# Queries and keys of an attention in two scaled 16-bit parts

**Profiler page.** How to read it: one execution, slowest core, us unless ns; L and a number is a source line. 1 busy time by engine, 2 the same in 40 slices (tenths; PEclk the granted TensorE clock), 3 DMA queues, 4 the chain that set the end, 5 groups by cost and what they waited for, 6 DMA issues and landing times. The chain is left out here.

```text
span 3154.7 us, 56524 instructions
## 1 busy us (share of the span) xinstructions
PE 3023.4 (96%) x19008; PEld 2478.3 (79%) x19008; DVE 2008.5 (64%) x3978; ACT 1055.7 (33%) x1697; POOL 1276.8 (40%) x638
## 2 busy tenths in 40 slices
PE   6999999999999999999699999999969999999997
PEld 4888888887889989989477777777757878878886
DVE  5666666664434434434467777777747888888887
ACT  3222222222212222221088888888850000000000
POOL 2333333332222222222278888888851222222221
PEclk8999999999999999999799999999989999999998
DMA  7666666658333333333577777777882211211210
GB/s 274 223 220 220 217 223 214 229 207 334 126 120 120 126 120 120 127 125 94 157 164 175 179 180 176 178 181 176 191 290 112 68 66 62 71 67 60 73 67 34
DMA packets 271131, 486.26 MB, mean 154 GB/s; under 512 B 85072, under 2 KB 151248, under 8 KB 270800
## 3 DMA queue, kind: packets, MB, share of 16 engines
q1 hardware_dynamic: 194848, 417.73, 43.9%
q10 hardware_dynamic: 71600, 50.87, 5.1%
q0 software_dynamic: 4608, 16.78, 1.4%
HBM read 317.01 MB, written 168.03 MB: 154 GB/s over the span
## 5 line engine op out<-in xcount | busy, mean ns | idle before, releaser
L1038 POOL TENSOR_TENSOR at_w_lo<-at_w_full,at_w_hi 128x1152 f16<-128x1152 f32 x256 | 625.4, 2447 | 158.5 <-ACT at_w_hi L1023 156.6
L1019 ACT ACTIVATE at_w_full<-at_ps_s 128x512 f32<-128x512 f32 (+3 forms) x768 | 358.5, 484 | 151.8 <-PE at_ps_s L1099 125.1
L1072 PE MATMUL at_ps_m<-at_k_twice,at_q_split 128*128 128x512 f32 (+2 forms) x768 | 329.0, 432 | 15.0 <-DMA at_k_twice<-k_hi_d 14.6
L1510 DVE SCALAR_TENSOR_TENSOR ff_vx<-ff_h_x,ff_w 128x1024 bf16<-128x1024 f32 x256 | 315.3, 1232 | 4.5
L1121 PE MATMUL at_ps_o<-at_v_parts,at_w_hi 128*128 128x130 f16 x2304 | 304.5, 221 | 0.0
L1023 ACT ACTIVATE at_w_hi<-at_w_full 128x1152 f16<-128x1152 f32 x256 | 298.1, 1165 | 8.1
L1167 DVE CUSTOM_DVE_ANT_0 at_masked<-at_ps_m,at_mask_q 128x384 bf16<-128x384 f32 (+3 forms) x512 | 261.9, 521 | 53.4 <-PE at_ps_m L1072 31.1
L1119 PE MATMUL at_ps_o<-at_v_parts,at_w_lo 128*128 128x65 f16 x2304 | 285.9, 194 | 2.4 <-POOL at_w_lo L1038 2.4
L1088 PE MATMUL at_ps_s<-at_q_split,at_k_twice 128*128 128x512 f32 (+2 forms) x768 | 278.1, 362 | 3.0 <-ACT at_w_full L1019 2.1
L490 POOL TENSOR_TENSOR kv_ck_lo<-kv_w_raw,kv_ck_hi 128x1024 fp32r<-128x1024 f32 x64 | 155.3, 2427 | 305.7 <-ACT kv_ck_hi L357 230.1
L71 PE MATMUL pr_ps_q<-pr_xt_hi,fr_w_hi 128*128 128x256 f32 x960 | 272.8, 284 | 4.8 <-DMA fr_w_lo<-w_lo_d 3.9
(11 more groups left out here) (172 smaller groups left out, 7686.2 us busy)
## 6 DMA issues: line engine op xcount, KB each, us to landing
fr_xt_raw<-in_x_t SPq DMA_DIRECT2D x64, 512.0 KB, 5.2
at_k_twice<-k_hi_d SPq DMA_DIRECT2D x128, 256.0 KB, 5.3
v_parts_d<-kv_cv_parts SPq DMA_DIRECT2D x32, 520.0 KB, 3.2
at_v_parts<-v_parts_d SPq DMA_DIRECT2D x64, 260.0 KB, 2.7
w_hi_d<-kv_ck_hi SPq DMA_DIRECT2D x32, 512.0 KB, 2.6
w_lo_d<-kv_ck_lo SPq DMA_DIRECT2D x32, 512.0 KB, 2.7
kv_w_raw<-in_ctx_t SPq DMA_DIRECT2D x32, 512.0 KB, 4.6
kv_w_raw<-in_ctx_v SPq DMA_DIRECT2D x32, 512.0 KB, 5.4
```

The costliest lines, as they stand in the source:

```text
L1019: act.activation(w_full[:, p, at + start:at + last], ps_s[slot % 2][:, start - first:last - first], ACT.Exp, scale=DH ** -0.5).then_inc(w_ ...
L1038: pool.tensor_tensor(w_lo[:, p, :], w_full[:, p, :], w_hi[:, p, :], ALU.subtract).then_inc(w_lo_ready, 1)
L1072: mm = pe.matmul(out[:, 0:last - first], q_split[:, a, i * P:(i + 1) * P], k_twice[:, a, first:last], start=True, stop=True)
L1510: dve.scalar_tensor_tensor(out=product, in0=h, scalar=0.0, in1=w2[:, k, :], op0=ALU.max, op1=ALU.mult, accum_out=logits[:, k:k + 1]).then_ ...
```

**Old kernel.**

| what | value |
|---|---|
| time, median of 3 (lowest, highest) | 3154.43 us (3152.01, 3154.66) |
| profiled execution, its own time | 3156.4 us |
| its span, mean granted TensorE clock | 3154.7 us, 0.981 |

**Computes.**

```python
Q, K, V = split(x @ W_in.T + b_in, 3)          # first layer, linear attention
Q, K = rope(Q), rope(K)                        # first half of the columns
A = sum_over_tokens(K / max(norm(K), 1e-12) * V)
x = layernorm(x + (A * Q) @ W_out.T + b_out + x)

q, k, v = heads(x), heads(ctx), heads(ctx)     # second layer, causal attention, scale 1/8
x = layernorm(x + softmax(causal(q @ k.T / 8)) @ v)

h = relu(x @ W1 + b1)                          # third layer, soft mixture of experts
x = layernorm(x + sum_k softmax(h @ W2 + b2)[k] * (U[k] @ (V[k] @ x)))
```

**Patch.** The attention's queries and keys are kept as a high and a low part in float16 instead of 32-bit words. Queries are scaled by 2^10, keys by a power of their head's largest value; the exponential takes the scale back and adds the constant shift from two one-column tiles. Row maxima go into two rows of float16. The low part of the keys is made by VectorE instead of GpSimd, after the scale is known. Weight rows have a raw buffer of their own. The spreading matmul's operands are now of type float32r, and the junk output of the squares lies in PSUM. Cut to its core:

```diff
-                def rows(m):
-                    act.wait_ge(ck_loaded, 16 * m + 16)
-                    act.wait_ge(ck_hi_stored, 16 * m + 16)
-                    act.activation(ck_hi[:, :], ck_raw, ACT.Copy).then_inc(ck_hi_ready, 1)
+                def weights(n):
+                    act.wait_ge(wr_loaded, 16 * n + 16)
+                    act.wait_ge(ck_lo_ready, n * 2 + 1)
+                    act.wait_ge(ck_hi_stored, 32 * n + 16)
+                    act.activation(ck_hi[:, :], wr_raw[:, :], ACT.Copy).then_inc(ck_hi_ready, 1)
+                def keys(t):
+                    act.wait_ge(scale_ready, t + 1)
+                    act.wait_ge(ck_lo_ready, t * 2 + 2)
+                    act.wait_ge(ck_hi_stored, 32 * t + 32)
+                    act.activation(keys_hi16, ck_raw, ACT.Copy, scale=key_scale[:, 0:1]).then_inc(ck_hi_ready, 1)
...
-        channel_top, tops = shared.sb("kv_channel_top", [P, 1]), shared.sb("kv_tops", [P, P])
+        channel_top, tops = shared.sb("kv_channel_top", [P, 1]), shared.sb("kv_tops", [P, P], F32R)
...
+            wr_raw = c.sb("kv_wr_raw", [P, D])
+            ps_junk = c.ps("kv_ps_junk", [P, D])
...
-                pool.tensor_tensor(ck_lo[:, :], ck_raw, ck_hi[:, :], ALU.subtract).then_inc(ck_lo_ready, 1)
+                pool.tensor_tensor(ck_lo[:, :], wr_raw[:, :], ck_hi[:, :], ALU.subtract).then_inc(ck_lo_ready, 1)
...
+                def keys_lo(t):
+                    dve.wait_ge(ck_hi_ready, t * 2 + 2)
+                    dve.wait_ge(ck_lo_stored, 32 * t + 32)
+                    dve.scalar_tensor_tensor(out=keys_lo16, in0=ck_raw, scalar=key_scale[:, 0:1], in1=keys_hi16,
+                                             op0=ALU.mult, op1=ALU.subtract).then_inc(ck_lo_ready, 1)
...
                 for i in range(C):
                     if i == 1:
-                        store_hi(ROWS - 1, k_hi_d, TILES - 1)
+                        store_keys_hi(TILES - 1)
                     if i == 3:
-                        store_lo(ROWS - 1, k_lo_d, TILES - 1)
+                        store_keys_lo(TILES - 1)
...
-        q_split = c.sb("at_q_split", [P, AHEAD, S], F32R)
-        k_twice = c.sb("at_k_twice", [P, AHEAD, S], F32R)
-        q_shift = c.sb("at_q_shift", [P, 2, S], F32R)
-        k_rest = c.sb("at_k_rest", [P, 2, S], F32R)
+        q_split = c.sb("at_q_split", [P, AHEAD, S], F16)
+        k_twice = c.sb("at_k_twice", [P, AHEAD, S], F16)
+        q_shift = c.sb("at_q_shift", [P, 2, S], F16)
+        k_rest = c.sb("at_k_rest", [P, 2, S], F16)
...
-                                       ACT.Exp, scale=DH ** -0.5).then_inc(w_full_ready, 1)
+                                       ACT.Exp, bias=shift[:, 0:1], scale=head_unit[:, u:u + 1]).then_inc(w_full_ready, 1)
...
                 def period(h, before2, before, after, after2, after3):
+                    n, _, u, _, _ = h
+                    act.activation(head_unit[:, u:u + 1], unit_all[:, bass.ds(n, 1)], ACT.Copy).then_inc(unit_copied, 1)
+                    act.wait_ge(unit_copied, n + 1)
                     for p in range(STEPS):
-                        weights(h[0], p)
+                        weights(n, u, p)
...
-                    dve.tensor_scalar(minus_max[:, u, :], ps_t, -1.0, SHIFT, ALU.mult, ALU.add).then_inc(t_read, 1)
+                    dve.tensor_scalar(minus_max[:, u, 0, :], ps_t, -2.0 ** -ROW_LOG2, None, ALU.mult).then_inc(shift_chain, 1)
+                    dve.wait_ge(shift_chain, n + 1)
+                    dve.scalar_tensor_tensor(out=minus_max[:, u, 1, :], in0=ps_t, scalar=-2.0 ** -ROW_LOG2,
+                                             in1=minus_max[:, u, 0, :], op0=ALU.mult, op1=ALU.subtract).then_inc(t_read, 1)
```

More of the change, by code:

```diff
@@ L48 @@
 VCOLS = PARTS * VG
-TOP_LOG2 = 14
+TOP_LOG2 = 12
+X_LOG2 = 10
+ROW_LOG2 = 15
+KEY_MASKED = -1e38
 TOP_FLOOR = 1e-28
@@ L97, in stage_front @@
 def stage_front(nc, sems, a_all, unit_all, ident, x, x_t, w_in_t, b_in, rope_rows, ctx_t, ctx_v, w_out_t, b_q, b_out, rope_cols,
-                w1, v_t, u_t, k_hi_d, k_lo_d, w_hi_d, w_lo_d, v_parts_d, x1, x1_hi_t, x1_lo_t):
+                w1, v_t, u_t, k_d, w_hi_d, w_lo_d, v_parts_d, x1, x1_hi_t, x1_lo_t):
     with ExitStack() as stage:
@@ L116, in stage_front @@
         ones = shared.sb("kv_ones", [P, 1])
-        channel_top, tops = shared.sb("kv_channel_top", [P, 1]), shared.sb("kv_tops", [P, P])
-        all_ones = shared.sb("kv_all_ones", [P, P])
+        channel_top, tops = shared.sb("kv_channel_top", [P, 1]), shared.sb("kv_tops", [P, P], F32R)
+        all_ones = shared.sb("kv_all_ones", [P, P], F32R)
         head_tops, head_scale = shared.sb("kv_head_tops", [P, 2]), shared.sb("kv_head_scale", [P, 2])
+        key_scale = shared.sb("kv_key_scale", [P, 1])
         with ExitStack() as early:
@@ L125, in stage_front @@
             ck_hi, ck_lo = c.sb("kv_ck_hi", [P, S], F32R), c.sb("kv_ck_lo", [P, S], F32R)
+            keys_hi16, keys_lo16 = (t[:, :].bitcast(F16)[:, 0:S] for t in (ck_hi, ck_lo))
             xt_hi = c.sb("fr_xt_hi", [P, 2, C, P], F32R)
@@ L143, in stage_front @@
         block_lo = c.sb("pr_xt_lo", [P, 2, C, P], F32R)
-        cols = c.sb("pr_cols", [P, 2, D], F32R)
+        cols = c.sb("pr_cols", [P, 2, D], F16)
         rows = c.sb("pr_rows", [P, 2, D])
+        bo = c.sb("pr_bo", [P, D])
         q_t = c.sb("pr_q_t", [P, C, N])
@@ L173, in stage_front @@
         a_ready, a_read = c.sem("kv_a_ready"), c.sem("kv_a_read")
-        ck_loaded, cv_loaded = c.sem("kv_ck_loaded"), c.sem("kv_cv_loaded")
+        ck_loaded, cv_loaded, wr_loaded = c.sem("kv_ck_loaded"), c.sem("kv_cv_loaded"), c.sem("kv_wr_loaded")
         ck_hi_ready, ck_lo_ready = c.sem("kv_ck_hi_ready"), c.sem("kv_ck_lo_ready")
@@ L221, in load_context @@
                 def load_context(t):
-                    sp.wait_ge(ck_lo_ready, t * 2 + 2)
+                    sp.wait_ge(ck_lo_ready, t * 2 + 1)
                     sp.dma_start(ck_raw, ctx_t[bass.ds(t * P, P), :]).then_inc(ck_loaded, 16)
@@ L229, in load_weight_rows, with store_weight_rows, store_keys_hi, store_keys_lo @@
                 def load_weight_rows(n, kind):
[L230 to L244, removed]
+                    if not isinstance(n, int) or n > 0:
+                        sp.wait_ge(ck_lo_ready, n * 2)
+                    raw = wr_raw[:, :].rearrange("p (c r) -> p c r", c=2) if kind == "v" else wr_raw[:, :]
+                    sp.dma_start(raw, weight_rows(kind, n)).then_inc(wr_loaded, 16)
+                def store_weight_rows(n):
+                    sp.wait_ge(ck_hi_ready, n * 2 + 1)
+                    sp.dma_start(w_hi_d[bass.ds(n * P, P), :], ck_hi[:, :].bitcast(F32)).then_inc(ck_hi_stored, 16)
+                    sp.wait_ge(ck_lo_ready, n * 2 + 2)
+                    sp.dma_start(w_lo_d[bass.ds(n * P, P), :], ck_lo[:, :].bitcast(F32)).then_inc(ck_lo_stored, 16)
+                def store_keys_hi(t):
+                    sp.wait_ge(ck_hi_ready, t * 2 + 2)
+                    sp.dma_start(k_d[bass.ds(t * P, P), 0:S], keys_hi16).then_inc(ck_hi_stored, 16)
+                def store_keys_lo(t):
+                    sp.wait_ge(ck_lo_ready, t * 2 + 3)
+                    sp.dma_start(k_d[bass.ds(t * P, P), S:2 * S], keys_lo16).then_inc(ck_lo_stored, 16)
                 def store_values(t):
@@ L252, in begin @@
                     load_context(t)
-                    store_rows(t * 2 + 1, k_hi_d, k_lo_d, t)
                     load_weight_rows(t + 1, kind)
+                    store_keys_hi(t)
+                    store_keys_lo(t)
                 def end(t):
-                    store_rows(t * 2 + 2, w_hi_d, w_lo_d, t + 1)
+                    store_weight_rows(t + 1)
                     store_values(t)
@@ L289, in _ @@
                 load(1, 1)
+                load_weight_rows(0, "q")
                 sp.wait_ge(w_lo_ready, PIECES)
-                load_weight_rows(0, "q")
-                store_rows(0, w_hi_d, w_lo_d, 0)
+                store_weight_rows(0)
                 begin(0, "q")
@@ L368, in context @@
                 def context(t):
-                    rows(t * 2 + 1)
-                    rows(t * 2 + 2)
+                    keys(t)
                     values(t)
+                    weights(t + 1)
                 def split_block(n, hi):
@@ L383, in columns @@
                     act.wait_ge(cols_hi_stored, t * 16 + 16)
-                    act.activation(cols_hi, ps_t[:, :, :].rearrange("p c s -> p (c s)"),
-                                   ACT.Copy).then_inc(cols_hi_ready, 1)
+                    act.activation(cols_hi, ps_t[:, :, :].rearrange("p c s -> p (c s)"), ACT.Copy,
+                                   scale=2.0 ** X_LOG2).then_inc(cols_hi_ready, 1)
                 def store_columns(t):
@@ L413, in _ @@
                     act.activation(w_hi[:, n // C, n % C, :], staged[n % STAGED], ACT.Copy).then_inc(w_hi_ready, 1)
-                rows(0)
+                weights(0)
```

(92 more changed lines are left out.)

13 lines of the change are left out of this document (6 added, 7 removed).

**Outcome.** Change in run time: +0.95%.

| kernel | median (us) | lowest to highest | ratio, 95% interval |
|---|---|---|---|
| before | 3153.22 | 3150.59 to 3154.66 | 1 |
| with the change | 3182.81 | 3180.94 to 3185.16 | 1.0095 (1.0078 to 1.0113) |

A forecast was written before the change was run, and what follows sets the result against it. It took TensorE to bound the attention, with ScalarE's chain almost level. Net 0.3 to 0.4 us a head gave 19 to 26 us; 22 + 4 + 2 - 6 = 22 us less, 3132 us, range 3108 to 3158.

The forecast's parts named there:

- TensorE saves 0.08 us behind each of 12 pieces of the maxima a head: Attention, TensorE: 16-bit weight loads are hidden behind pieces of the maxima; 0.96 us a head, 61 us over 64 heads.
- ScalarE's chain: Attention: score banks wait on exponential, copy, exponential, 2.95 us; two steps gain nothing, the other two about 0.26 us each.
- The other side: Attention: exponentials 0.05 us longer each lose 0.6 us a head; with 10 us lost before queries, 3170 us; slower 0.12.
- The one-column copy and its wait: Attention, the step crossing to the next head: the added copy and wait cost about 0.2 us.
- Outside the attention: Spreading matmul saves about 4 us, shorter loads at the attention's start 2; key scale and queued loads cost 3 to 8.
- VectorE's new subtraction: Outside the attention, on VectorE: about 2 us a tile, fitting its idle time.

**Why the prediction was wrong.**

The prediction was 3132 us, 22 us faster than before; the kernel takes 3183 us, 30 us slower.

**The main cause** is that the exponential now takes its scale and its shift from one-column tiles instead of a fixed number and none. Each of the two adds about 90 ns to every exponential, whatever its columns: 593 ns at 512 columns with neither, 684 with either one, 772 with both. There are 12 exponentials for each of 64 heads, and they lie in the chain by which ScalarE frees the two score banks: TensorE waited 2 us for a bank before the change and 103 us after it. Put into the old kernel alone, the two operands cost 46 us (3200.44 against 3154.59 us); taken out of the changed one, they give back 51 us (3182.81 to 3131.65 us). The Trainium skill, ScalarE: Activation LUTs, section "What ACT_TABLE_LOAD costs", says that "each `[128,1]` pointer operand adds ≈ 93 ns"; the runs agree, with 91 and 88 ns.

The steps, one by one:

- *TensorE saves 0.08 us behind each of 12 pieces of the maxima a head, 0.96 us.* Right, and a little more. Behind a 256-column piece the next matmul now starts after 0.12 us, before after 0.20 us; behind 384 and 512 columns 0.10 and 0.09 us are saved. The weight load's median went from 190 to 98 ns. The Trainium skill, TensorE: Matmul & The Clock Gate, section "Weight-path perf modes — Fast Weight Load (FWL) and DoubleRow", has loads of 128 non-fp32 weights about twice as fast; the trace agrees in that ratio. That the load is what the matmul waited for was read from the timeline and not tried by itself.
- *ScalarE's chain, exponential, copy, exponential, limits two of a head's four steps, so that only about 0.52 us of the 0.96 come through, before the new copy's price.* Right as a mechanism and near in size. With ScalarE's work as it was before the change (neither operand, no copy for each head) an undisturbed head takes 11.21 us against 11.81: 0.60 us come through, and the kernel takes 3107 us, 1.5% less than before. In that kernel TensorE still waits 0.47 us a head for an exponential, and 0.31 us for VectorE's maxima, which the prediction didn't name.
- *The other side: exponentials 0.05 us longer each, 3170 us.* The prediction named the true cause, but as a supposition of 0.05 us, with a chance of 0.12 for slower, and left it out of its sum. (Its own terms, 0.6 us a head lost against 0.35 gained and 10 us lost outside against 6 saved, make nearer 3174 us.) **This is the step that failed**: a term of 0.18 us for each exponential, 2.16 us of ScalarE's time a head, was taken as zero in the sum. Of it 0.81 us reach the time from one head to the next (12.41 against 11.60 us). The price could have been read before the change. In the stage ahead of the attention two activations of 256 columns take one operand each from a tile, the first its scale and the second its shift:

```profile
L407 ACT ACTIVATE pr_y_hi<-pr_q_t,pr_a_cur 128x256 fp32r<-128x256 f32 x128 | 52.7, 497 | 7.6 <-DVE pr_q_t L761 7.6
L399 ACT ACTIVATE pr_q_t<-pr_ps_q,pr_bq 128x256 f32<-128x256 f32 x120 | 48.8, 472 | 242.3 <-PE pr_ps_q L73 131.0 <-DVE pr_y_lo L766 111.3
```

  Against the 375 ns of an exponential of 256 columns with neither, they point to 0.12 and 0.10 us for one operand, although they differ from it in more than the operand; 0.09 us was measured.
- *The one-column copy and its wait cost 0.2 us a head.* The right place, half the size: 0.38 us, 24 us in all (3131.65 against 3107.21 us). The copy itself lasts 0.19 us. The exponential that waits for it starts 0.19 us after its end, where it otherwise overlaps the end of the instruction ahead.
- *Outside the attention a few us either way, 0 in sum.* Right, and small. TensorE ended keys and values at 757 instead of 763 us, 6 us earlier (4 were forecast), and then waited 7.1 us for the first block's low part, 1.0 us before; GpSimd had stood for 21 us until the last keys' low part was stored. The queries start 0.5 us later in all. VectorE's new subtraction took 1.28 us a tile (2 were forecast) and fitted in. Not forecast was the end of the attention: in the kernel before, the last four heads were 8.0 us longer than others, with waits of TensorE for their loads; with the change, and neither operand nor copy, it was 1.2 us.

Without the two operands the changed kernel takes 3131.65 us, and the prediction said 3132. That is partly luck: the copy cost 12 us more than forecast, and the better gain of a head (5 us) and the shorter last heads (7 us) made up for it.

How the parts add up, against the 3154.69 us of the kernel before: the rest of the change saves 47 us (3107.21 us), the copy and its wait cost 24 of them (3131.65 us), and the operands cost 51 (3182.81 us), which leaves 28 us lost; against the 3153.22 us measured beside the change it is 30. The same operands cost 46 us in the old kernel and 51 in the changed one; that fits a head whose steps each take the larger of ScalarE's and TensorE's time, as ScalarE is last in more of them once TensorE is quicker. Of the 47 us saved, about 35 lie in the first 59 heads and 9 in the last four. Some 7 of these 9 fit the shorter waits for loads; a head's query and key loads are half as large, and the DMA share of the attention went from 0.77 to 0.40, but this was not tried apart from the matmuls.

**What to carry to other kernels.**

A fixed number and a one-column tile in the same place of an activation didn't cost the same here: count the tile operands, multiply by the number of activations, and ask whether ScalarE's chain is on the path. Where one is needed, price it from an activation in the trace that already has one. A cost that a prediction can name belongs in its sum at the best price that the trace gives, not beside it. When a 16-bit form moves its scaling into another engine's instruction, that engine's price belongs in the sum; here the rest of the change was worth 47 us, and the operands and the copy took all of it and more. A one-column instruction that the next one waited for cost twice its duration, 0.38 us for 0.19.

**What the runs showed of the hardware.**

- In these runs the price of an exponential's one-column operand is fixed and additive, and the same for scale and shift: 593, 684, 772 ns at 512 columns, 278, 367, 455 ns at 128.
- An activation that need not wait for the one ahead starts before that ends: 1.07 us after the start of a 1.16 us copy, with or without operands. One that waits on a semaphore for it starts 0.19 us after its end.
- VectorE's subtraction of the values' low part (512 columns) had a mean of 1521 ns before and of 748 ns after the change, though nothing in it was edited. The mean before mixes two sorts, about 745 and 2480 ns. In a tile at 304 us, the first of the two subtractions started 0.48 us after a subtraction of GpSimd and took 2476 ns, ending 0.56 us after it; the second took 742 ns. In the tile at 259 us GpSimd had ended 0.20 us ahead, and both took 745 ns. After the change none took more than 753 ns; the subtraction of the keys, which GpSimd did there before, is VectorE's now. No run changed this alone.
